# Token rows numbered by partition, and layer norms applied on VectorE

**Trace summary.** The page is one execution under the profiler, slowest core; times in us unless marked ns, Lnnn a source line. Parts: engine busy times, 40 slices in busy tenths (PEclk is TensorE's granted clock), DMA queues, the critical chain, the costliest instruction groups (busy, mean ns, idle before and its releaser), DMA issues.

```text
span 516.5 us, 9318 instructions
## 1 busy us (share of the span) xinstructions
PE 414.2 (80%) x2952; PEld 329.5 (64%) x2952; DVE 269.5 (52%) x981; ACT 217.8 (42%) x484; POOL 203.3 (39%) x326
## 2 busy tenths in 40 slices
PE   0628366799888998989898897789899999999724
PEld 0216244566666666667575665678799999999612
DVE  5895624345456556565665654466633434343334
ACT  1065323255555455554553342275344343434202
POOL 5701100001221244445543446567775454545500
PEclk9977867699999999999997976899999999999955
DMA  8999175546444354555542002736788777777189
GB/s 304 418 417 374 62 180 127 124 112 136 107 127 111 92 123 96 139 141 145 145 119 49 24 17 66 249 114 191 202 259 246 216 245 220 236 225 232 46 217 280
DMA packets 62530, 89.52 MB, mean 173 GB/s; under 512 B 5969, under 2 KB 53009, under 8 KB 60433
## 3 DMA queue, kind: packets, MB, share of 16 engines
q1 hardware_dynamic: 57712, 79.15, 52.1%
q0 software_dynamic: 4544, 9.38, 5.4%
q10 hardware_dynamic: 224, 0.40, 0.2%
HBM read 47.68 MB, written 41.22 MB: 172 GB/s over the span
## 4 chain that ended last, share of the span: by engine, by line
PE 59%; DVE 19%; DMA 8%; issue 5%; SPq 4%; ACT 3%; POOL 1%; POOLq 0%; ACTq 0%
PE banks L1308 13%; PE banks L1299 12%; PE banks L1205 6%; PE banks L1185 4%; PE banks L1168 3%; PE banks L1180 3%; DMA max_rows<-max_row 3%; PE banks L1191 2%; SPq L373 2%; DVE scratch L714 2%; DMA qk_parts_list<-qk_parts 2%; PE banks L1149 1%; PE banks L1284 1%; ACT xn L555 1%; DVE qk_parts L785 1%
## 5 line engine op out<-in xcount | busy, mean ns | idle before, releaser
L796 DVE TENSOR_REDUCE neg_blk<-banks 128x6 f32<-128x768 f32 x64 | 61.3, 957 | 97.8 <-PE banks L1185 97.7
L495 POOL DMA_INDIRECT expert_out<-scratch,target x78 | 74.9, 960 | 55.5 <-DVE target L1001 39.6
L620 ACT ACTIVATE scratch<-banks,wpack 128x256 f32<-128x256 f32 x156 | 61.2, 476 | 75.4 <-PE banks L1299 75.1
L585 ACT ACTIVATE probs<-banks 128x768 f32<-128x768 f32 x64 | 51.9, 810 | 83.0 <-PE banks L1191 82.3
L1308 PEld LDWEIGHTS banks<-wpack,scratch 128*128 128x128 f32 x624 | 75.3, 192 | 4.9 <-ACT scratch L620 3.2
L1308 PE MATMUL banks<-wpack,scratch 128*128 128x128 f32 x624 | 76.3, 275 | 2.7 <-DVE scratch L990 2.7
L1299 PE MATMUL banks<-scratch,wpack 128*128 128x256 f32 x312 | 75.5, 386 | 0.0
L481 POOL DMA_INDIRECT expert_rows<-rows,slot x64 | 63.1, 986 | 23.1 <-issue 17.1
L1299 PEld LDWEIGHTS banks<-scratch,wpack 128*128 128x128 f32 x312 | 57.3, 194 | 6.4
L1205 PE MATMUL banks<-probs,v_sb 128*32 128x256 f32 (+1 forms) x512 | 57.9, 350 | 2.8 <-ACT o_sb L590 2.8
L990 DVE TENSOR_TENSOR scratch<-banks,wpack 128x256 f32<-128x256 f32 x39 | 16.6, 425 | 77.2 <-PE banks L1308 77.2
(11 more groups left out here) (220 smaller groups left out, 686.7 us busy)
## 6 DMA issues: line engine op xcount, KB each, us to landing
wpack<-in_wpack SPq DMA_DIRECT2D x39, 578.0 KB, 4.0
expert_rows<-wpack SPq DMA_DIRECT2D x1, 16640.0 KB, 43.6
qk_parts_list<-qk_parts SPq DMA_DIRECT2D x48, 256.0 KB
q_st<-qk_parts_list SPq DMA_DIRECT2D x32, 192.0 KB, 3.4
k_st<-qk_parts_list SPq DMA_DIRECT2D x32, 192.0 KB, 4.5
scratch<-expert_rows SPq DMA_DIRECT2D x39, 130.0 KB, 3.3
scratch<-expert_out SPq DMA_DIRECT2D x16, 256.0 KB, 5.3
x_res<-in_x SPq DMA_DIRECT2D x8, 256.0 KB, 6.6
```

The lines of the kernel that those rows point to most:

```text
L495: eng.indirect_dma_start(out=d_y, out_offset=bass.IndirectOffsetOnAxis(target[:, i % YBUF, h:h + 1], 0), in_=yw[:, i % YBUF, h, :], in_off ...
L585: eng.activation(probs[:, v % 2, :, :], t_pair[:, :, 0:384], ACT.Exp).then_inc(exp_done, 1)
L620: last = eng.activation(g_sb[:, i % 2, f, :], h_banks(i, f), ACT.Gelu_apprx_tanh, bias=wpack[:, i % WBUF, PACK - FC + f:PACK - FC + f + 1])
L796: eng.tensor_reduce(neg_blk[:, n % 2, s, :, :], s_pair[:, :, 0:384].rearrange("p a (b c) -> p a b c", b=3), X, ALU.max, negate=True).then_ ...
```

**Timings so far.**

| | us |
|---|---|
| median of 3 runs | 518.63 (515.85 to 523.59) |
| the profiled execution's own time | 518.27 |
| its span | 516.5 |
| TensorE busy | 414.2 (80%) |
| VectorE busy | 269.5 (52%) |
| ScalarE busy | 217.8 (42%) |
| GpSimd busy | 203.3 (39%) |

**Task.**

```python
x = x + conv_gate(group_norm(x))         # 16 images, 128 channels, 16 x 16
t = to_tokens(x)                         # 16 x 256 tokens of 128 channels
t = t + attention(ln(t), Wq, Wk, Wv, Wo) # 8 heads of 16, causal, within an image
xf = ln(t)                               # 4096 tokens
logits = xf @ Wr                         # 8 experts, the 2 best are kept
w = top2_weights(softmax(logits / 2.5))
for e in range(8):
    h = gelu(xf @ W1[e] + b1[e])         # 128 -> 512
    out = out + w[:, e:e+1] * (h @ W2[e] + b2[e])
t = t + out
x = from_tokens(t)
# ln(v) = (v - mean(v)) / sqrt(var(v) + 1e-5), over the 128 channels
```

**Modification.** Two things. First, the order of rows: token row p*32 + t of the output list now belongs to partition p and tile t, where it was t*128 + p, so that a picked load of four tiles reads 2 KB runs in each partition; the row loads of an MLP tile take rows 2p and 2p + 1 to partition p, where it was p and 128 + p. Second, the two layer norms are applied by VectorE as (x - mean) * rstd, where ScalarE did rstd * x + (-mean * rstd) with two more GpSimd steps before it. The norms stand first in VectorE's slots, and the gates of the first part are divided around one slot in another way.

```diff
 # sync: row loads and picked loads
-              d_rows[bass.ds(first, SLOT), :].rearrange("(h p) c -> p h c", p=128)).then_inc(
+              d_rows[bass.ds(first, SLOT), :].rearrange("(p h) c -> p h c", p=128)).then_inc(
...
-            y_v = d_y[0:2 * N, :].rearrange("(c t p) d -> p c t d", c=2, p=128)
+            y_v = d_y[0:2 * N, :].rearrange("(c p t) d -> p c t d", c=2, p=128)
 # gpsimd
-            eng.iota(row_no[:, :], [[0, 1]], base=0, channel_multiplier=1, **imprecise)
+            eng.iota(row_no[:, :], [[0, 1]], base=0, channel_multiplier=2, **imprecise)
...
-                last = eng.iota(rows[:, c, :, TCOL:TCOL + 1].bitcast(I32), [[128, TILES], [0, 1]], base=c * N,
-                                channel_multiplier=1)
+                last = eng.iota(rows[:, c, :, TCOL:TCOL + 1].bitcast(I32), [[1, TILES], [0, 1]], base=c * N,
+                                channel_multiplier=TILES)
...
             def power1(m):
                 wait(eng, ln1_mv, m + 1)
-                wait(eng, ln1_normed, m)
                 eng.tensor_tensor(ve1[:, :], mv1[:, :, 1], eps[:, :], ALU.add).then_inc(ln1_var, 1)
                 wait(eng, ln1_var, m + 1)
                 eng.tensor_tensor(rs1[:, :], ve1[:, :], minus_half[:, 0:2], ALU.pow).then_inc(ln1_rstd, 1)
-                wait(eng, ln1_rstd, m + 1)
-                eng.tensor_tensor(mr1[:, :], mv1[:, :, 0], rs1[:, :], ALU.mult).then_inc(ln1_mr, 1)
-                wait(eng, ln1_mr, m + 1)
-                eng.tensor_tensor(nb1[:, :], zero2[:, :], mr1[:, :], ALU.subtract).then_inc(ln1_nb, 1)
 # power2 in the same way
 # scalar
-            def norm1(m):
-                wait(eng, ln1_nb, m + 1)
-                wait(eng, res_copied, m + 1)
-                wait(eng, t2_done, m)
-                for t in range(2):
-                    last = eng.activation(xn1[:, t, :], res[:, 2 * m + t, :], ACT.Identity, scale=rs1[:, t:t + 1],
-                                          bias=nb1[:, t:t + 1])
-                last.then_inc(ln1_normed, 1)
-            def norm2(n):
-                wait(eng, ln2_nb, n + 1)
-                for t in range(2):
-                    last = eng.activation(rows[:, 0, 2 * n + t, 0:C], res[:, 2 * n + t, :], ACT.Identity,
-                                          scale=rs2[:, t:t + 1], bias=nb2[:, t:t + 1])
-                last.then_inc(ln2_normed, 1)
...
-                if image_at(t, 17) is not None:
-                    norm2(image_at(t, 17))
...
-                    norm1(image_at(t, -9))
 # vector
+            def norm1(m):
+                wait(eng, ln1_rstd, m + 1)
+                wait(eng, t2_done, m)
+                for t in range(2):
+                    last = eng.tensor_scalar(xn1[:, t, :], res[:, 2 * m + t, :], mv1[:, t, 0:1], rs1[:, t:t + 1],
+                                             ALU.subtract, ALU.mult)
+                last.then_inc(ln1_normed, 1)
+            def norm2(n):
+                wait(eng, ln2_rstd, n + 1)
+                for t in range(2):
+                    last = eng.tensor_scalar(rows[:, 0, 2 * n + t, 0:C], res[:, 2 * n + t, :], mv2[:, t, 0:1],
+                                             rs2[:, t:t + 1], ALU.subtract, ALU.mult)
+                last.then_inc(ln2_normed, 1)
...
             def ln1_stats(m):
                 wait(eng, res_copied, m + 1)
-                wait(eng, ln1_mr, m)
+                wait(eng, ln1_normed, m)
...
-                    last = eng.scalar_tensor_tensor(t_valid[:, late, h], t_row[:, late, 0], float(128 * h),
+                    last = eng.scalar_tensor_tensor(t_valid[:, late, h], t_row[:, late, 0], float(h),
...
             def slot_work(t):
+                if image_at(t, -9) is not None:
+                    norm1(image_at(t, -9))
+                if image_at(t, 17) is not None:
+                    norm2(image_at(t, 17))
                 if image_at(t, 4) is not None:
                     image_max(image_at(t, 4))
                 if unit_at(t, 0) is not None:
                     block_max(unit_at(t, 0))
...
-            for c in range(2, 8):
+            for c in range(2, 4):
                 gate(c)
-            for t in range(FIRST_SLOT + 3, LAST_SLOT + 1):
+            slot_work(FIRST_SLOT + 3)
+            for c in range(4, 8):
+                gate(c)
+            for t in range(FIRST_SLOT + 4, LAST_SLOT + 1):
                 slot_work(t)
```

More of the change, by code:

```diff
@@ L89, in hybrid_kernel @@
         ones = sb("ones", [128, 1, 1])
-        eps, zero2 = sb("eps", [128, 2]), sb("zero2", [128, 2])
+        eps = sb("eps", [128, 2])
         xf = scratch[:, 0:N]
@@ L115, in hybrid_kernel @@
         rs1, rs2 = sb("rs1", [128, 2]), sb("rs2", [128, 2])
-        mr1, mr2 = sb("mr1", [128, 2]), sb("mr2", [128, 2])
-        nb1, nb2 = sb("nb1", [128, 2]), sb("nb2", [128, 2])
         xn1, xn_t = sb("xn1", [128, 2, C]), sb("xn_t", [C, HW])
@@ L210, in hybrid_kernel @@
             "gate_logits", "gate_done", "gated", "conv_done"))
-        (t1_done, res_copied, ln1_bn, ln1_mv, ln1_var, ln1_rstd, ln1_mr, ln1_nb, ln1_normed, t2_done, xt1_copied, qk_done,
+        (t1_done, res_copied, ln1_bn, ln1_mv, ln1_var, ln1_rstd, ln1_normed, t2_done, xt1_copied, qk_done,
          v_done, v_copied, hi_done, lo_done) = (sem(n) for n in (
-             "t1_done", "res_copied", "ln1_bn", "ln1_mv", "ln1_var", "ln1_rstd", "ln1_mr", "ln1_nb", "ln1_normed",
+             "t1_done", "res_copied", "ln1_bn", "ln1_mv", "ln1_var", "ln1_rstd", "ln1_normed",
              "t2_done", "xt1_copied", "qk_done", "v_done", "v_copied", "hi_done", "lo_done"))
@@ L220, in hybrid_kernel @@
         o_taken, o_parts = sem("o_taken"), sem("o_parts")
-        (o_recip, o_normed, o_turned, o_copied, wo_done, x2_added, ln2_bn, ln2_mv, ln2_var, ln2_rstd, ln2_mr, ln2_nb,
+        (o_recip, o_normed, o_turned, o_copied, wo_done, x2_added, ln2_bn, ln2_mv, ln2_var, ln2_rstd,
          ln2_normed, x2_turned, x2_copied) = (sem(n) for n in (
              "o_recip", "o_normed", "o_turned", "o_copied", "wo_done", "x2_added", "ln2_bn", "ln2_mv", "ln2_var",
-             "ln2_rstd", "ln2_mr", "ln2_nb", "ln2_normed", "x2_turned", "x2_copied"))
+             "ln2_rstd", "ln2_normed", "x2_turned", "x2_copied"))
         (r_logits, lg_read, r_chain, r_gap, r_exp, r_keep, r_pos, pos_read, r_slots, tables,
@@ L395, in _ @@
             eng.memset(eps[:, :], LN_EPS)
-            eng.memset(zero2[:, :], 0.0)
             eng.memset(all_ones[:, :], 1.0)
@@ L448, in power1 @@
                 eng.tensor_tensor(rs1[:, :], ve1[:, :], minus_half[:, 0:2], ALU.pow).then_inc(ln1_rstd, 1)
-                wait(eng, ln1_rstd, m + 1)
-                eng.tensor_tensor(mr1[:, :], mv1[:, :, 0], rs1[:, :], ALU.mult).then_inc(ln1_mr, 1)
-                wait(eng, ln1_mr, m + 1)
-                eng.tensor_tensor(nb1[:, :], zero2[:, :], mr1[:, :], ALU.subtract).then_inc(ln1_nb, 1)
             def power2(n):
                 wait(eng, ln2_mv, n + 1)
-                wait(eng, ln2_normed, n)
                 eng.tensor_tensor(ve2[:, :], mv2[:, :, 1], eps[:, :], ALU.add).then_inc(ln2_var, 1)
@@ L459, in power2 @@
                 eng.tensor_tensor(rs2[:, :], ve2[:, :], minus_half[:, 0:2], ALU.pow).then_inc(ln2_rstd, 1)
[L460 to L463, removed]
             def second_copy(m):
@@ L826, in ln2_stats @@
                 wait(eng, x2_added, n + 1)
-                wait(eng, ln2_mr, n)
+                wait(eng, ln2_normed, n)
                 eng.bn_stats(st2[:, 0, :], res[:, 2 * n, :])
```

**Forecast.** It took a latency chain to bind the start, TensorE attention and the MLP, and VectorE the end; gains of 2 + 2 + 3.4, about 7.5 us, from 518.6 gave 511 us, 8 times in 10 between 503.5 and 518.

**Effect.** New time over old: 0.9846, so faster.

The changed kernel takes 511.52 us, the median of 6 runs (509.5 to 515.7), against 518.55 us for the kernel before in the same comparison (515.85 to 523.59): a ratio of 0.9846, with a 95% interval of 0.98 to 0.9893. That is about 8 us less by the ratio, 7.0 us by the medians.

The account below looks back on a forecast made before the run.

Parts of the forecast that it names:

- The start: First images' latency chain: dropping two products saves about 1.0 us an image, three times, less 0.5 us; 2 us counted.
- Attention: TensorE's 5.5 us wait ahead of the turn of xn mostly goes; norm2's wait for GpSimd limits the gain to 2 us.
- The MLP: In the MLP TensorE is busy throughout, so longer row reads move nothing.
- The end: Eight final sums: with 2 KB runs loads outrun VectorE; eight rounds of 1.44 us end at 508.0, 3.4 us less.
- The strongest way to the other side: Norm waits ahead of block max stop VectorE, then TensorE, 0.4 us in half of 64 slots: 13 us, giving 524 us.

**Why the prediction was right in its sum, and where its terms were not.**

The kernel was forecast at 511 us, 7.5 us less than before, and took 511.52 us, 7.0 us less by the medians. The main cause of the gain is the first layer norm: applied on VectorE straight behind GpSimd's power, without the two products that ScalarE's form needed. With that alone (rows and second norm as before) the time was 0.9826 of the kernel before, about 9 us less; the row numbering alone gave 0.9978, the second norm alone 0.9978. And it takes both halves: with the two products put back ahead of the same VectorE norm the ratio was 1.0022, and with the norm left on ScalarE, only put first in its slot, 0.9924. The intervals of these ratios are 0.3 to 0.6% wide to each side, so how the 8 us divide to the microsecond is not shown. The new division of the gates was never run by itself; the run with the two products put back had it too, and gained nothing. The sum came out by luck: a start counted too low, an end counted too high, and a part given back that no term held.

- **The start: forecast 2 us, measured 5.8 us.** This is the term that was most mis-sized. The forecast took 1.0 us an image for three images, up to the first exponential, less 0.5 us for the norm put among the gates. The saving of one image was read nearly right: the norm now ends 0.6 us after the power, where it ended 1.5 us after it. Up to the first exponential the trace shows 2.5 us (94.27 to 91.80), as forecast. But the pipeline is not full there. TensorE went on waiting for the first norm of every image up to the eighth, near 137 us. In all it waited 16.2 us from 50 us on and 10.5 us in the changed kernel: seven images waited 0.45 to 1.66 us less each, and the first 0.7 us more. So the turned copy of the norm came 1.35, 2.17, 3.67 and 4.11 us earlier for the second to fifth image, and the 17th of the 64 exponentials, where the fifth image starts, came 5.8 us earlier. With the first norm alone moved it came 5.5 us earlier, with both norms alone 3.6 us. About 1.7 us of what was saved here lies in the waits that the forecast gave to attention.
- **TensorE's clock has a smaller part in the start.** There the granted clock went between 0.50 and 1.00, that is between the levels of 1.2 and 2.4 GHz. From 50 us to exponential 17 TensorE was busy for 74.3 us in the kernel before and 73.2 in the changed one with the same matmuls. That is at most 1.1 us of the 5.8, and two traces at the same clock differ by as much. With the first norm alone moved it was busy for 73.9 us, and still 5.5 us were gained. With both norms moved and the rows as before the mean clock was 0.82 in place of 0.84, TensorE was busy for 75.6 us, and only 3.6 us were gained with the same waits for the norm. The Trainium skill, "TensorE: Matmul & The Clock Gate", Part 1, says that the gate passes half or all of the clock by how busy the engine has lately been. Two rows of the start agree: from 72 to 76 us the clock was 0.90 in the changed kernel, whose TensorE had been busy 2.87 us of the 4 ahead, and 0.50 in the kernel before, with 1.03 us of 4. With the two products put back, TensorE was busy for all of these 4 us, and the clock of the next 4 was still 0.50.
- **Attention: forecast 2 us out of a wait of 5.5 us, measured 2.1 us.** The number held, but for another reason than was given. The forecast took the wait of TensorE ahead of the turn of the normed rows, 5.5 us, and counted 2 us of it. Between exponentials 17 and 49 the time fell from 116.7 to 114.7 us, 0.52 us for two images; the wait there fell from 3.6 us to nothing. The reason given for counting 2 and not 5 was that the second norm's wait for GpSimd would hold up the block maximum. It does wait, 10.7 us in all from 110 to 300 us, yet the matmuls of the scores wait no more than 0.2 us for the block maximum there: VectorE's idle time took it all. What came back was TensorE's wait ahead of the turn of the maxima, 2.2 us before and 4.3 after between these exponentials. It is not due to the norms on VectorE: with the first norm on ScalarE, put first in its slot, it was also 4.3 us, and with the second norm alone on VectorE it was as before (1.7 us from 110 to 250 us in both).
- **The MLP: forecast no change.** From 400 to 480 us TensorE is busy throughout in both. The row loads in runs of 1040 bytes in place of 520 bytes move nothing that can be seen.
- **The end: forecast 3.4 us, measured 1.6 us in the changed kernel's trace and 2.4 us in that with the renumbering alone.** The forecast had all eight sums bound by VectorE, in rounds of 1.44 us, once the loads read runs of 2 KB. The loads do outrun VectorE: from the second round on the sums follow each other by 1.34 us, bound by VectorE, better than the 1.44 us assumed. But the sum had no wait between the first pair of loads and the second, and that pair landed 3.2 us after the first (496.14, 499.34), which leaves VectorE idle for 1.78 us; in the kernel before it was idle for 0.95 us there. Windows of the changed kernel (busy time and count of PE, PEld, DVE, ACT and POOL, then granted clock, DMA share, GB/s) show that the transfers moved 272 GB/s in these 4 us and 404 GB/s in the next:

```profile
496.00:500.00 4.00, 1.09 (x4) 0.71 (x4) 2.04 (x3) 0.60 (x1) 0.00 (x0) 0.50 0.90 272
500.00:504.00 4.00, 2.76 (x11) 1.96 (x12) 3.90 (x7) 1.20 (x2) 0.00 (x0) 0.50 1.06 404
```

  In the kernel before the second of these windows had 293 GB/s, with runs of 512 bytes:

```profile
500.00:504.00 4.00, 2.23 (x8) 1.43 (x8) 3.16 (x6) 1.13 (x3) 0.00 (x0) 0.50 1.20 293
```

  The Trainium skill, "DMA: Bandwidth & Descriptors", section "Why small descriptors are slow (HBM only)", puts a fixed cost on each packet; that the same bytes in runs of 2 KB move at 404 in place of 293 GB/s agrees.
- **What no term held: the clock late in attention.** In the profiled execution 7.0 us were given back from exponential 49 to the last GELU, with a granted clock of 0.53 from 290 to 310 us (0.83 before). Exponentials 57 to 64 took 32.7 us, where the kernel before took 28.8 and the kernel with only the first norm on VectorE 28.4. The kernel with both norms on VectorE and the rows as before took 32.7 us too, at a clock of 0.58. The terms measured before that stretch and at the end add up to 9.5 us, and the medians show 7.0, so in the middle execution some 2.5 us were given back (an estimate: the difference of the two).

The strongest way to the other side, put at 524 us, was that the norms' waits ahead of the block maximum stop VectorE and then TensorE. It did not come: the matmuls of the scores waited 0.2 us for the block maximum from 110 to 300 us, and 1.4 us with the two products put back, when the kernel took 521.71 us against 520.6 before.

**What to carry to other kernels.**

In a pipeline that fills through a chain across engines, count what a shorter chain saves for every image until the pipeline is full, not only until its first output: here about 1 us an image came to 5.7 us of waiting over eight images, where three had been counted. Take the window of such a wait wide enough that the same images lie in it in both kernels. Moving a step to another engine has two effects, its place in the new queue and the form it takes there; try them apart, since the better place alone (on ScalarE) gave 4 us, VectorE with the old long chain nothing, and VectorE with the short chain 9 us. A norm written as (x - mean) * rstd needs only the power ahead of it, and this was worth more than the engine that runs it: first in its slot and with the long chain, the norm gave a ratio of 0.9924 on ScalarE and 1.0022 on VectorE.

**What the runs showed of the hardware that was not expected.**

Six executions of the changed kernel lay between 509.5 and 515.7 us, and the granted clock goes with them: the mean was 0.905 in the fastest and 0.886 in the slowest. So a kernel can gain in one stretch and lose it in another in the same execution; a single profile would have put the gain at 2.5 us of span.

Why the clock fell lower late in attention in the changed kernel's profiled execution stays open. From 250 to 270 us, before it fell, it was 1.00 in both, with TensorE busy for 18.47 of the 20 us in the changed kernel and for 18.99 us in the kernel before. From 290 to 310 us the kernels with one norm on VectorE show 0.71 (first) and 0.66 (second), the two with both norms there 0.53 (the changed one) and 0.58 (rows as before), but each of these is a single execution.

With 16 loads of 256 KB in flight, the first pair landed as fast as before (3.8 us after the first issue) but the second 3.2 us later, although more than the 1.05 MB of two pairs had been moved by then: 193 GB/s over 492 to 496 us and 255 GB/s over the next 3.3 us are 1.6 MB. So later loads had moved bytes before the second pair was complete.
